# Another split of the wide group's value products over four steps of an attention loop

## The chip, the cores and the metric

One core of one Trainium2 chip runs the whole kernel. The metric is the device time of one execution in microseconds. Times of an engine, a line or a step come from one profiled execution.

## The reference

Two blocks of a transformer on x of 2 x 1024 tokens with 128 channels. Each block adds attention of the normalised x, then a feed-forward layer of the normalised x. The change touches attention alone; both attentions are causal, with heads of 64 channels.

```python
q, k, v = (heads of inputs @ W)            # layer 0: 32 query heads on 16 key heads; layer 1: 16 on 16
scores = einsum('bhqd,bhkd->bhqk', q, k) / 8 + bias      # bias: a slope per head in layer 0, none in layer 1
attn = softmax(where(causal, scores, -inf))
out = einsum('bhqk,bhkd->bhqd', attn, v)                 # the value products
x = x + out.reshape(B, S, heads * 64) @ W_out
```

## The kernel before

Attention runs over units: a unit is one batch and one pair of heads, 32 units in layer 0 and 16 in layer 1. A unit has eight query tiles of 128 queries, and its sequence is cut into eight key tiles of 128 keys. One step `s` of the loop starts one query tile; t is `s % 8`, the query tile in its unit. The query tiles 0 to 3 of a unit form the narrow group (g = 0, four key tiles), the tiles 4 to 7 the wide group (g = 1, eight key tiles). Because attention is causal, query tile t needs key tiles 0 to t.

The engines share the work of a query tile like this, with semaphores between them:

- TensorE makes the scores of both heads (`scores`, line 445), into one PSUM area for each head. Six matmuls per chunk of up to 512 keys; from t = 4 on there are two chunks. The scores of step s wait for the reduction of step s - 1 of the same head (line 443), since there is one area for each head.
- VectorE reduces the scores of each head to `prob` and `neg_max` (`most`, line 585).
- ScalarE takes the exponential (line 528), VectorE the reciprocal of the row sums (line 605), POOL scales `prob` with it (line 398).
- Three steps later (`LAG`) TensorE transposes the scaled tile (`turn`, line 461) into PSUM banks, and ScalarE and VectorE move it to `PT` (lines 537 and 596).
- When the four query tiles of a group lie in `PT`, TensorE makes the value products (`values`, line 476): for each key tile one product for each head, accumulated in the bank `O` over the key tiles of the group. Each product shows as two matmuls in the trace, so that a key tile is four. Key tiles on the diagonal have fewer query columns: in the wide group key tiles 0 to 4 have 512 columns, 5 has 384, 6 has 256 and 7 has 128.
- After the last key tile ScalarE copies `O` to `o_sb` (line 562), TensorE multiplies with the output weights (`out`, line 489) and VectorE adds to x (line 614).

TensorE's order in a step is written out by hand (lines 495 to 510): the turn of tile s - 3 (first chunk), the scores of step s, the turn's second chunk if there is one, the output product if one is due, the projections of the next unit if due, and last the value products that `values_due` names. Each engine runs its own list of instructions in order.

`values_due(s)` (line 291) returns the group and the key tiles for the step. For the wide group of a unit the four parts come in the next unit's steps with t = 3, 4, 5 and 6; for the narrow group two parts come in the steps with t = 7 and t = 1. ScalarE's list asks the same function only for the last tile of a group, to place the copy of `O` (lines 557 to 562).

Of the kernel before, what the change touches and what calls it, by code (L numbers as in the profile page):

```python
# [202 lines left out]
class Attention:  # L203
# [87 lines left out]
    def values_due(self, s):  # L291

        e = s - LAG - 4
        q, part = e // 4, e % 4
        if not 0 <= q < self.n // 4 or (q % 2 == 0 and part % 2):
            return None, ()
        return q, (2 * part, 2 * part + 1) if q % 2 else (part, part + 1)

    def outed(self, s):
        for late in (7, 9):  # L300
# [865 lines left out]
```

How the kernel before makes its waits and increments, by code:

```python
def wait(eng, sem, value):  # L60
    if isinstance(value, int) and value <= 0:
        return
    eng.wait_ge(sem, value)
# [40 lines left out]
    def vector(self, dve, hi=None, lo=None, loaded=None):  # L105
# [2 lines left out]
        def then(ins):
            n[0] += 1
            ins.then_inc(self.dve_done, 1)
            dve.wait_ge(self.dve_done, n[0])
        for g in range(self.STEPS + 1):
            if g < self.STEPS:
                s = slice(g * LANES, (g + 1) * LANES)
                if loaded is not None:
                    dve.wait_ge(loaded[g], 16)
                nc.vector.reduce_sum(self.sum[:, s], x[:, s, :], axis=AX.X).then_inc(self.summed, 1)
            if g >= 1:
                s = slice((g - 1) * LANES, g * LANES)
                dve.wait_ge(self.summed, g)
                nc.vector.tensor_scalar(self.neg_mean[:, s], self.sum[:, s], -1.0 / C, None, ALU.mult)\
                    .then_inc(self.mean_ready, 1)
        def var(half):
            s = slice(half * NT // 2, (half + 1) * NT // 2)
            dve.wait_ge(self.squared, (half + 1) * self.STEPS // 2)
            nc.vector.tensor_scalar(self.var[:, s], self.squares[:, s], 1.0 / C, EPS, ALU.mult, ALU.add)\
                .then_inc(self.var_ready, 1)
# [1 line left out]
        def scale(half):  # L132
            s = slice(half * NT // 2, (half + 1) * NT // 2)
            dve.wait_ge(self.std_ready, half + 1)
            then(nc.vector.reciprocal(self.rstd[:, s], self.std[:, s]))
```

## Time and profile before

| what | before |
|---|---|
| median of 3 runs | 1588.3 us |
| lowest and highest | 1584.54 and 1594.88 us |
| the profiled execution | 1587.68 us, of which its span 1585.8 us |
| TensorE busy | 1456.6 us (92%) |
| VectorE busy | 1136.3 us (72%) |
| ScalarE busy | 1091.9 us (69%) |
| POOL busy | 617.1 us (39%) |

The span goes from the first to the last instruction of the profiled execution. An engine's busy time is the time in which at least one of its instructions is shown running; for TensorE the ends of the matmuls are modelled. PE is TensorE, DVE is VectorE, ACT is ScalarE.

### The profile page before, as it was taken

Reading aid. Unit: us, or ns where it says so; the run is one execution under the profiler, and the core shown is the slowest. Engines: PE = TensorE matmul, PEld = TensorE weight load, DVE = VectorE, ACT = ScalarE, POOL = GpSimd, SP = SyncE. Lnnn points to the kernel's source line nnn. Section 1 sums busy time; section 2 is a strip of 40 time slices with the busy share of each in tenths; the row PEclk is TensorE's granted clock in tenths of the full one; section 3 lists DMA queues with packets and bytes.
Section 4 is the critical chain, followed back from the end, with each engine's and each line's share of the span. In section 5 each row is a group of like instructions: output and inputs, shape, how many; then the busy total and the mean of one; then the engine's idle time right before and its main releaser. Section 6 shows DMA issues by size and latency. Waiting matters only on the chain. (4 is left out here: it accounts for less than half of the span.)

```text
span 1585.8 us, 39035 instructions
## 1 busy us (share of the span) xinstructions
PE 1456.6 (92%) x14462; PEld 956.5 (60%) x14462; DVE 1136.3 (72%) x3007; ACT 1091.9 (69%) x2610; POOL 617.1 (39%) x868
## 2 busy tenths in 40 slices
PE   5899999999999999999999996877999999999993
PEld 4566666666666666666666664555666666666652
DVE  5677777777777777777777775356777777777763
ACT  4777777777777777777777775246777777777753
POOL 2344444444444444444444432013444444444430
PEclk9999999999999999999999998979999999999995
DMA  1000000000000000000000000000000000000000
GB/s 50 5 2 7 7 2 7 7 1 7 7 2 7 7 7 2 7 7 2 7 7 1 4 2 16 7 17 5 1 7 7 2 6 7 2 7 3 1 2 28
DMA packets 19440, 10.99 MB, mean 7 GB/s; under 512 B 7849, under 2 KB 18994, under 8 KB 19250
## 3 DMA queue, kind: packets, MB, share of 16 engines
q1 hardware_dynamic: 19250, 8.47, 2.0%
q8 instruction: 118, 1.93, 0.5%
q14 instruction: 72, 0.59, 0.1%
HBM read 7.41 MB, written 1.05 MB: 5 GB/s over the span
## 5 line engine op out<-in xcount | busy, mean ns | idle before, releaser
L398 POOL TENSOR_SCALAR a_prob<-a_prob,a_recip 128x128 f32<-128x128 f32 (+7 forms) x768 | 567.5, 752 | 846.9 <-DVE a_recip L605 846.9
L528 ACT ACTIVATE a_prob<-a_prob,a_neg_max 128x128 f32<-128x128 f32 (+7 forms) x768 | 593.3, 773 | 167.0 <-DVE a_neg_max L585 160.9
L585 DVE CUSTOM_DVE_ANT_0 a_prob<-scores,a_rel 128x128 f32<-128x128 f32 (+7 forms) x768 | 550.0, 754 | 139.8 <-PE scores L445 134.1
L476 PE MATMUL O<-a_PT,a_V 128*64 128x512 f32 (+3 forms) x2304 | 433.8, 498 | 0.0
L461 PE MATMUL TP<-ident,a_prob 64*128 64x64 f32 x4616 | 367.6, 231 | 14.1 <-ACT a_PT L537 7.9
L461 PEld LDWEIGHTS TP<-ident,a_prob 64*128 64x128 f32 x4616 | 278.7, 138 | 162.9 <-issue 121.5
L445 PE MATMUL scores<-a_Kh,a_Qh 64*128 64x512 f32 (+3 forms) x1152 | 277.2, 391 | 30.0 <-DVE a_neg_max L585 27.1
L596 DVE COPY a_PT<-TP 128x512 f32<-128x512 f32 (+3 forms) x384 | 211.4, 551 | 61.6 <-PE TP L461 61.6
L537 ACT ACTIVATE a_PT<-TP 128x512 f32<-128x512 f32 (+3 forms) x385 | 188.5, 490 | 96.0 <-PE TP L461 51.8
L461 PE MATMUL PJ<-ident,a_prob 64*128 64x64 f32 x2296 | 237.5, 231 | 8.6 <-ACT a_PT L537 3.9
L476 PEld LDWEIGHTS O<-a_PT,a_V 128*64 128x64 f32 x2304 | 140.2, 136 | 171.4 <-issue 124.5
L445 PE MATMUL scores<-a_Kl,a_Qh 64*128 64x512 f32 (+3 forms) x1152 | 236.4, 349 | 0.0
L461 PEld LDWEIGHTS PJ<-ident,a_prob 64*128 64x128 f32 x2296 | 180.1, 138 | 82.8 <-issue 59.3
L445 PE MATMUL scores<-a_Kh,a_Ql 64*128 64x512 f32 (+3 forms) x1152 | 228.8, 344 | 0.0
L445 PEld LDWEIGHTS scores<-a_Kh,a_Qh 64*128 64x128 f32 x1152 | 139.9, 190 | 61.5 <-DVE a_neg_max L585 44.8
L528 ACT ACTIVATION_READ_ACCUMULATOR a_prob<-a_prob,a_neg_max 128x1 f32 x768 | 147.2, 192 | 0.0
L445 PEld LDWEIGHTS scores<-a_Kh,a_Ql 64*128 64x128 f32 x1152 | 133.4, 185 | 12.1
L445 PEld LDWEIGHTS scores<-a_Kl,a_Qh 64*128 64x128 f32 x1152 | 129.7, 186 | 8.2
L596 DVE COPY a_PT<-PJ 128x384 f32<-128x384 f32 (+2 forms) x192 | 106.0, 552 | 31.2 <-PE PJ L461 31.2
L537 ACT ACTIVATE a_PT<-PJ 128x512 f32<-128x512 f32 (+3 forms) x191 | 93.1, 488 | 46.9 <-PE TP L461 40.4
L572 DVE TENSOR_TENSOR a_Kl<-scores,a_Kh 128x512 fp32r<-128x512 f32 x96 | 66.4, 692 | 66.6 <-ACT a_Kh L519 66.6
L519 ACT ACTIVATE a_Kh<-scores 128x512 fp32r<-128x512 f32 x96 | 57.4, 598 | 58.5 <-PE scores L427 58.4
(137 smaller groups left out, 1376.8 us busy)
## 6 DMA issues: line engine op xcount, KB each, us to landing
x<-L_attn_inputs SPq DMA_DIRECT2D x4, 256.0 KB, 4.3
a_raw<-L_attn_W_qkv SPq DMA_DIRECT2D x16, 64.0 KB, 2.0
a_raw<-L_attn_W_qkv SPq DMA_DIRECT2D x32, 32.0 KB, 1.9
a_w_o<-L_attn_W_out SPq DMA_DIRECT2D x16, 64.0 KB, 1.8
out<-x SPq DMA_DIRECT2D x1, 1024.0 KB, 6.0
a_wv<-L_attn_W_qkv SPq DMA_DIRECT2D x1, 512.0 KB, 6.2
a_wv<-L_attn_Wv SPq DMA_DIRECT2D x1, 512.0 KB, 3.7
a_raw<-L_attn_Wq SPq DMA_DIRECT2D x8, 64.0 KB, 2.2
```

Of the source, the lines that this page charges most:

```text
L398: nc.gpsimd.tensor_scalar(p, p, self.recip[:, h, e % 4:e % 4 + 1], 0.0, ALU.mult, ALU.add)\
L445: mm = nc.tensor.matmul(core.S[h][:, k0:k1], q[rows, :], k[rows, 0:k1 - k0], start=(i == 0), stop=(i == 2))
L461: mm = nc.tensor.transpose(self.bank(rs[half])[:, col:col + D], self.prob[h][e % 4][rows, k * P:(k + 1) * P], core.ident[rows, rows])
L476: mm = nc.tensor.matmul(core.O[h * D:(h + 1) * D, lo:512], self.V[:, b * QT + k, j * D:(j + 1) * D], self.PT[g][:, h, k, lo:512], start=(k ...
L519: nc.scalar.activation(self.split_of(u, m)[0][:], core.S[m % 2][:, 512:1024], ACT.Copy)\
L528: nc.scalar.activation(p[:, 0:nk], p[:, 0:nk], ACT.Exp, bias=self.neg_max[:, h, e % 4:e % 4 + 1], scale=-1.0, accum_out=self.row_sum[:, h, ...
L537: nc.scalar.activation(self.PT[t // 4][:, :, 4 * c:4 * c + nk, q0:q0 + D], self.bank(r)[:, 0:2 * nk * D].rearrange("p (h k q) -> p h k q", ...
L572: nc.vector.tensor_tensor(lo[:], core.S[m % 2][:, 512:1024], hi[:].bitcast(F32), ALU.subtract)\
L585: nc.vector.tensor_tensor_reduce(out=self.prob[h][s % 4][:, 0:nk], in0=core.S[h][:, 0:nk], in1=self.rel[:, SEQ - nk:SEQ], scale=-slope / 8 ...
L596: nc.vector.tensor_copy(self.PT[t // 4][:, :, 4 * c:4 * c + nk, q0:q0 + D], self.bank(r)[:, 0:2 * nk * D].rearrange("p (h k q) -> p h k q" ...
```

## The change

The wide group's key tiles are split in another way over the same four steps: 0 and 1 in the step with t = 3, 2 alone with t = 4, 3 and 4 with t = 5, and 5 to 7 with t = 6. Before, each of the four steps had two key tiles. The narrow group's parts stay, and the order of the key tiles stays.

```diff
@@ values_due
         if not 0 <= q < self.n // 4 or (q % 2 == 0 and part % 2):
             return None, ()
-        return q, (2 * part, 2 * part + 1) if q % 2 else (part, part + 1)
+        return q, (range(0, 2), range(2, 3), range(3, 5), range(5, 8))[part] if q % 2 else (part, part + 1)
```

## Rows read from the trace of the kernel before

**Rows 1.** The page: busy time and share by engine; TensorE's granted clock in 40 slices.

```profile
PE 1456.6 (92%) x14462; PEld 956.5 (60%) x14462; DVE 1136.3 (72%) x3007; ACT 1091.9 (69%) x2610; POOL 617.1 (39%) x868
...
PEclk9999999999999999999999998979999999999995
```

**Rows 2.** Windows in both loops: stretch, length, busy by engine, granted clock, DMA.

```profile
110.00:960.00 850.00, 824.90 (x8633) 535.36 (x8634) 645.99 (x1712) 625.41 (x1476) 372.06 (x530) 1.00 0.02 5
...
1080.00:1500.00 420.00, 404.04 (x4209) 263.35 (x4209) 318.96 (x852) 309.53 (x733) 177.79 (x246) 1.00 0.02 4
```

**Rows 3.** TensorE's waits (total us, times, longest), and one in layer 1's timeline.

```profile
PE scores L445 <- DVE a_neg_max L585: 27.1, 58, 0.5
...
1212.95 0.50 PE L445 MATMUL scores<-a_Kh,a_Qh 64*128 64x512 f32 x1 [0.48 <-DVE a_neg_max L585]
```

**Rows 4.** Windows of one unit's steps: 5, 7, and all eight summed.

```profile
519.76:523.15 3.39, 3.39 (x44) 1.96 (x40) 2.48 (x6) 2.33 (x5) 1.01 (x3) 1.00 0.00 0
...
525.88:530.72 4.84, 4.36 (x48) 2.49 (x43) 3.76 (x7) 4.14 (x8) 1.80 (x2) 1.00 0.00 0
...
sum 28.73, PE 27.88 PEld 18.14 DVE 21.86 ACT 21.17 POOL 13.43; mean PE 3.48 PEld 2.27 DVE 2.73 ACT 2.65 POOL 1.68
```

**Rows 5.** Timeline, TensorE, same unit: start, length, instruction, count, idle before.

```profile
517.50 1.94 PE L476 MATMUL O<-a_PT,a_V 128*64 128x512 f32 x8
519.37 0.27 PE L461 MATMUL PJ<-ident,a_prob 64*128 64x64 f32 x1
...
519.76 0.48 PE L445 MATMUL scores<-a_Kh,a_Qh 64*128 64x512 f32 x2
...
520.98 1.72 PE L476 MATMUL O<-a_PT,a_V 128*64 128x512 f32 x8
522.63 0.27 PE L461 MATMUL TP<-ident,a_prob 64*128 64x64 f32 x1
...
523.15 0.48 PE L445 MATMUL scores<-a_Kh,a_Qh 64*128 64x512 f32 x2
...
524.55 0.87 PE L476 MATMUL O<-a_PT,a_V 128*64 128x256 f32 x8
525.36 0.71 PE L461 MATMUL TP<-ident,a_prob 64*128 64x64 f32 x16
525.88 0.48 PE L445 MATMUL scores<-a_Kh,a_Qh 64*128 64x512 f32 x1
526.83 0.50 PE L445 MATMUL scores<-a_Kh,a_Qh 64*128 64x512 f32 x1 [0.48 <-DVE a_neg_max L585]
...
527.41 0.62 PE L445 MATMUL scores<-a_Kh,a_Qh 64*128 64x512 f32 x2
527.64 0.62 PE L445 MATMUL scores<-a_Kl,a_Qh 64*128 64x512 f32 x2
```

**Rows 6.** Timeline, VectorE, same unit: the reductions of steps 4 to 7.

```profile
517.61 0.82 DVE L585 CUSTOM_DVE_ANT_0 a_prob<-scores,a_rel 128x640 f32<-128x640 f32 x1 [0.58 <-PE scores L445]
...
518.36 0.82 DVE L585 CUSTOM_DVE_ANT_0 a_prob<-scores,a_rel 128x640 f32<-128x640 f32 x1
...
521.98 0.95 DVE L585 CUSTOM_DVE_ANT_0 a_prob<-scores,a_rel 128x768 f32<-128x768 f32 x1
...
525.68 1.09 DVE L585 CUSTOM_DVE_ANT_0 a_prob<-scores,a_rel 128x896 f32<-128x896 f32 x1
...
528.53 1.23 DVE L585 CUSTOM_DVE_ANT_0 a_prob<-scores,a_rel 128x1024 f32<-128x1024 f32 x1 [1.08 <-PE scores L445]
```

**Rows 7.** Timeline, POOL, same unit: the scaling of tile 2.

```profile
516.95 1.16 POOL L398 TENSOR_SCALAR a_prob<-a_prob,a_recip 128x384 f32<-128x384 f32 x2
```

**Rows 8.** Timeline, ScalarE, same unit: the copy of O, and step 7's exponential.

```profile
526.84 0.58 ACT L562 ACTIVATE a_o_sb<-O 128x512 f32<-128x512 f32 x1
...
529.79 1.15 ACT L528 ACTIVATE a_prob<-a_prob,a_neg_max 128x1024 f32<-128x1024 f32 x1 [0.70 <-DVE a_neg_max L585]
```

**Rows 9.** Groups of instructions by form: value matmuls of 512 columns.

```profile
L476 PE MATMUL O<-a_PT,a_V 128*64 128x512 f32 x1152 | 288.6, 609 | 0.0
```

## The prediction

> **What bounds the kernel now.** I read the page first: the TensorE row stands at 92% of the span, far above the other engines, and in a long stretch of each of the two attention loops it is busy 97% and 96% at a granted clock of 1.00 (824.90 of 850 us, 404.04 of 420 us) [rows 1, 2]. So the matmuls of a unit have to be issued in any order; what a new order can win is only the time in which TensorE stands still. Second, the list of waits: inside the loops the one TensorE wait that comes back in nearly every unit is on line 445, scores waiting for `neg_max` (58 times, up to 0.5 us) [rows 3]. Third, the timeline of one unit, engine by engine, to see in which step that wait falls. I call a step by its query tile t (0 to 7), as the change does. In the unit shown, step 4 ends and step 5 starts at 519.76, step 6 starts at 523.15, step 7 at 525.88; the unit's eight steps sum to 28.73 us, and 48 such units would be 1379 of the 1585.8 us [rows 4, 5].
>
> In step 7 the first head's first score matmul starts at 525.88 and the second head's only at 526.83 [rows 5]. VectorE's reduction of step 6 for the second head ran from 525.68 to 526.77 (1.09 us) [rows 6]; 0.06 us later TensorE goes on. So 0.95 us of TensorE goes here. In steps 5 and 6 the scores start at 519.76 and 523.15, after the reductions they need have ended (518.36 + 0.82 = 519.18; 521.98 + 0.95 = 522.93) [rows 5, 6]: there VectorE is done 0.58 and 0.22 us before TensorE needs it. The cover is uneven: step 4 has more work behind its scores than VectorE's reductions need, step 6 has too little. The same 0.48 us of shown idle time stands in a unit of the second layer (1212.95) [rows 3].
>
> How the 0.95 is measured is a choice. The row shows 0.48 us idle, because the first head's lone matmul is drawn as 0.48 us long; two matmul pairs of its shape with nothing between them start 0.23 us apart (527.41, 527.64), though each is drawn as 0.62 [rows 5]. I therefore take starts, not ends. The Trainium skill, "Perfetto Trace Analysis", section "Tensor Engine Instruction (MATMUL, LD_WEIGHTS)", says that the end shown for a matmul is computed from its size and not observed; by the idle column alone one would say that 0.48 us per unit is to be won and that a stop of 0.33 us in step 5 is free, which would be 46 x 0.48 = 22 us.
>
> **The change, term by term.** Nothing is added or removed: the same 32 wide value matmuls per unit run, in the same key order, in the same four places of TensorE's queue; the accumulation still ends in step 6. Two tiles move. Key tile 3 (512 columns) goes from step 4 to step 5, past the turn of tile 2 and the scores of step 5. Key tile 5 (384 columns) goes from step 5 to step 6, past the turn of tile 3 and the scores of step 6. No DMA and no POOL or SP instruction moves, and no other engine waits for a single key tile: ScalarE waits for the last one alone (line 559).
>
> Price of a tile, from value group to next transpose, start to start [rows 5]: 512+512 columns 519.37 - 517.50 = 1.87 us; 512+384 columns 522.63 - 520.98 = 1.65 us; 256+128 columns 525.36 - 524.55 = 0.81 us. All three are eight matmuls, so columns set the price: 1.06 us for 640 columns more, 0.85 us for a 512 tile, 0.64 us for a 384 tile, and some 0.17 us per group which stays in each step.
>
> Step 4: TensorE is done 0.85 us sooner, so the scores of step 5 are ready at 519.76 - 0.85 = 518.91. The first head's reduction ended at 517.61 + 0.82 = 518.43, so it may start. The second head's ended at 519.18; with the 0.06 us of step 7 it starts at 519.24. TensorE executes in order, so everything queued behind (the rest of the scores, value tiles 3 and 4, the turn of tile 3) waits with it: a new stop of 0.33 us. Net for the scores of step 5: 519.24 - 519.76 = -0.52 us. This term does not need the price of the lone tile, which no row shows: half of 1.87 would be 0.93, the columns say 0.85, and both reach 519.24 through the same reduction. POOL's scaling for the turn of tile 2 ends at 516.95 + 1.16 = 518.11 [rows 7], before that turn would start (518.52).
>
> Step 5: the value group becomes 512+512 in place of 512+384. Both forms are in the rows: 1.87 - 1.65 = +0.22, by columns +0.21. I take 0.21: the scores of step 6 stand at -0.52 + 0.21 = -0.31, at 522.84. Step 5's reductions follow their scores, so the second head's ends at 522.93 - 0.52 = 522.41: no stop there.
>
> Step 6: the reduction shifts with its scores by -0.31, and ends at 526.46. The value group has three tiles of 768 columns, twelve matmuls, a form no row shows. By columns it costs 0.81 + 0.64 = 1.45 us, and TensorE is ready for step 7 at 525.88 - 0.31 + 0.64 = 526.21. It then still stops for the second head until 526.52. So step 7 moves from 526.83 to 526.52: -0.31 us, and the stop that is left, 0.31 us, is a cushion for the unknown price. The other bound counts matmuls: 12/8 of the dearer 1.65 is 2.48 us, which would make TensorE late by 0.73 us. I take the columns, since eight matmuls at 0.81 and eight at 1.87 cannot be priced by number.
>
> After step 7 everything hangs on its scores: VectorE stood idle 1.08 us before the reduction of step 7 [rows 6], and ScalarE 0.70 us before the exponential after it [rows 8], so they move along. ScalarE copies O at 526.84, 0.31 earlier 526.53; the last value matmul is then issued before 525.7, so that copy, and the move of tile 4 behind it on ScalarE's queue, is not held up. If it were, the cover is 0.8 us.
>
> Sum: 0.31 us per unit. The moved products run beside the next unit's steps, so the first unit of each layer gains nothing, and the last group of each layer runs where no scores are left: 31 + 15 = 46 units (the 1152 value matmuls of 512 columns are 24 in each of 48 units [rows 9]). 46 x 0.31 = 14.3 us. The profiled execution took 1587.68 us (a span of 1585.8 and 1.9 around it), 0.6 below the median shown: 1588.3 - 14.3 = 1574.0.
>
> **Rivals.**
> 1. *No new stop in step 5.* The scores of step 5 would gain all of 0.85, step 6 0.64, step 7 0.64: 46 x 0.64 = 29 us, 1559. For it: the first head's reduction is in time by 0.48. Against: the second head's is not, by 0.33, and step 7 shows that TensorE holds there.
> 2. *Given back later, no change.* If another chain paced steps 7 to 2, the 0.31 would reappear as a wait there: 1588. For it: ScalarE is busy 4.14 of step 7's 4.84 us [rows 4]. Against: its 0.70 idle is a wait for step 7's reduction, and per unit no engine but TensorE comes near 28.73 us (VectorE 21.86) [rows 4, 8].
> 3. *The three-tile group is dear, slower.* Place: step 6. It decides from 1.45 + 0.31 (cushion) + 0.31 (gain) = 2.07 us on. At 2.48 step 7 starts 0.73 late of 526.52, 0.42 later than now: 46 x 0.42 = 19 us, 1607. For it: matmuls of 256 and 128 columns have a larger share of fixed time. Against: eight of them took 0.81.
> 4. *The clock falls.* Two short stops per unit replace one long one. If each new stop put step 5 at the lower of the two clock levels (1.2 for 2.4 GHz), its 3.39 us would double: 46 x 3.39 = 156 us, 1730 after the gain. It decides from 0.31 us per unit on, a tenth of step 5 at that level. Against: step 7, with a stop of 0.95 us, has a granted clock of 1.00, and so has the whole loop [rows 2, 4]. The Trainium skill, "TensorE: Matmul & The Clock Gate", section "A second HAM failure mode: psum-queue depth-cycling", says that frequent short idling between groups of matmuls can make the clock swing; by that rule this rival would be the case, and the trace, with a longer stop per unit and no fall, does not agree.
>
> **How the numbers follow.** Forecast 0.80, rival 1 0.05, rival 2 0.09, rival 3 0.04, rival 4 0.02. A measurement of this kernel tells about 1% (15.9 us) from no change; the forecast, 0.90%, lies just inside. The runs spread from 0.24% below to 0.41% above their median, so of the forecast's 0.80 I put 0.30 beyond 1% and 0.50 within. Faster 0.30 + 0.05 = 0.35; same 0.50 + 0.09 = 0.59; slower 0.04 + 0.02 = 0.06. Range: the forecast's own, 1574 less and plus that spread (1570 to 1580), widened by gains of 0.25 to 0.40 us per unit where the two unseen groups differ a little from their columns (11.5 to 18.4 us): 1567 to 1583. Left out are rivals 1 to 4, 0.20.
>
> **What would show it.** Right: in step 7 the second head's first score matmul starts 0.3 us after the first head's, not 0.95; a new such pair in step 5, 0.33 us apart; the lone-tile group takes about 1.02 us to the next transpose, the three-tile one about 1.45; a unit lasts 28.4 us; granted clock 1.00. Wrong: the three-tile group over 1.76 us (cushion gone), step 5's pair close together (rival 1), a unit of 28.7 us with longer waits after step 7 (rival 2), or a clock under 1.00 in the loop.

## The result and the profile after

The changed kernel takes 1576.49 us (median of 14 runs, 1574.59 to 1584.72), the kernel before 1586.95 us (14 runs). The ratio is 0.9935 with a 95% interval from 0.9919 to 0.9952, so the change wins 10.3 us, between 7.6 and 12.9. The forecast was a gain of 14.3 us and a time of 1574.0; the time lies in the range and within 1%, the gain is smaller than forecast.

Where it comes from is read first in 30 whole units of layer 0, from the first score matmul of unit 1 to that of unit 31. Columns of these windows: stretch, its length, busy time of PE, PEld, DVE, ACT and POOL with counts, granted clock, share of the DMA engines, GB/s. The second line of each fence is the first unit of layer 1. The kernel before:

```profile
71.82:932.74 860.92, 835.21 (x8760) 543.43 (x8755) 654.81 (x1740) 634.80 (x1501) 377.03 (x536) 1.00 0.02 5
1080.41:1102.61 22.20, 18.64 (x169) 12.64 (x169) 16.38 (x46) 16.33 (x40) 7.59 (x12) 1.00 0.01 1
```

The changed kernel:

```profile
71.97:925.15 853.18, 841.95 (x8758) 550.71 (x8755) 652.76 (x1740) 630.66 (x1501) 376.90 (x536) 1.00 0.02 5
1071.43:1099.13 27.70, 24.61 (x168) 17.08 (x169) 16.65 (x46) 16.52 (x40) 7.58 (x12) 0.72 0.00 1
```

A unit takes 853.18 / 30 = 28.44 us in place of 28.70: 0.26 us less, in 46 units 11.9 us. That lies in the measured interval. The two profiled executions differ by less, 1587.68 - 1579.75 = 7.9 us, chiefly because the first unit of layer 1 took 5.5 us longer at a granted clock of 0.72. That unit has no moved product; more traces (below) show that its length differs between executions of one kernel.

The steps 4 to 7 of one unit and the sum of its eight steps (windows of the changed kernel), to be held against [rows 4]:

```profile
512.51:515.07 2.56, 2.56 (x35) 1.55 (x31) 1.72 (x4) 1.51 (x4) 1.77 (x3) 1.00 0.04 10
515.07:519.05 3.98, 3.98 (x44) 2.21 (x40) 2.75 (x9) 2.71 (x7) 1.63 (x3) 1.00 0.00 0
519.05:522.42 3.37, 3.37 (x48) 2.31 (x43) 2.54 (x4) 2.23 (x4) 1.32 (x2) 1.00 0.02 5
522.42:526.62 4.20, 4.20 (x48) 2.49 (x43) 3.14 (x7) 3.50 (x8) 1.80 (x2) 1.00 0.00 0
...
sum 28.47, PE 28.10 PEld 18.38 DVE 21.79 ACT 21.02 POOL 13.42; mean PE 3.51 PEld 2.30 DVE 2.72 ACT 2.63 POOL 1.68
```

Step 5 grew from 3.39 to 3.98, step 6 from 525.88 - 523.15 = 2.73 to 3.37, and step 7 shrank from 4.84 to 4.20 [rows 4, 5]. Step 4 lost 0.86 us: from its value group to the next scores it was 519.76 - 517.50 = 2.26 and is 515.07 - 513.67 = 1.40 (lines below). The steps that nothing moved into or out of kept their length: steps 0 to 3 take 4.27, 2.94, 4.13 and 3.02 us, and took 4.27, 2.93, 4.13 and 3.02. TensorE's timeline of the same unit answers [rows 5] (start, length, instruction, count, idle time before it; TP and PJ are banks that the turn fills):

```profile
513.67 1.08 PE L476 MATMUL O<-a_PT,a_V 128*64 128x512 f32 x4
514.68 0.27 PE L461 MATMUL PJ<-ident,a_prob 64*128 64x64 f32 x1
...
515.07 0.84 PE L445 MATMUL scores<-a_Kh,a_Qh 64*128 64x512 f32 x2
515.41 0.49 PE L445 MATMUL scores<-a_Kl,a_Qh 64*128 64x512 f32 x1
...
516.66 1.94 PE L476 MATMUL O<-a_PT,a_V 128*64 128x512 f32 x8
518.53 0.27 PE L461 MATMUL TP<-ident,a_prob 64*128 64x64 f32 x1
...
519.05 0.48 PE L445 MATMUL scores<-a_Kh,a_Qh 64*128 64x512 f32 x2
...
520.45 1.52 PE L476 MATMUL O<-a_PT,a_V 128*64 128x384 f32 x12
521.90 0.71 PE L461 MATMUL TP<-ident,a_prob 64*128 64x64 f32 x16
522.42 0.81 PE L445 MATMUL scores<-a_Kh,a_Qh 64*128 64x512 f32 x2
522.74 0.72 PE L445 MATMUL scores<-a_Kl,a_Qh 64*128 64x512 f32 x2
```

In step 5 the line at 515.07 holds both heads' first matmuls. Started together, such a pair is drawn 0.48 us long (519.05); here it is 0.84, so that they no longer start together. The first head's next matmul, which stands right behind the second head's first, starts at 515.41: a stop of 0.34 us. In step 7 the same pattern is 522.42 and 522.74, with 0.81 us for the pair: 0.32 us, down from 0.95. It is the length of the pair that tells; the next matmul alone does not, since it also comes 0.32 us later where there is no stop (e6 below). By the single matmuls of the trace the second head starts 0.34 us behind the first in step 5 and 0.31 us in step 7, in every one of the 30 units. VectorE's second-head reductions of steps 4 and 6 say why (its timeline, answering [rows 6]):

```profile
514.53 0.82 DVE L585 CUSTOM_DVE_ANT_0 a_prob<-scores,a_rel 128x640 f32<-128x640 f32 x1
...
521.58 1.09 DVE L585 CUSTOM_DVE_ANT_0 a_prob<-scores,a_rel 128x896 f32<-128x896 f32 x1
```

514.53 + 0.82 = 515.35 and 521.58 + 1.09 = 522.67; TensorE goes on 0.06 to 0.07 us after each. The list of waits would mislead here. It answers [rows 3] with:

```profile
PE scores L445 <- DVE a_neg_max L585: 5.3, 13, 0.5
```

It fell from 27.1 us to 5.3 as if the stops were gone. A stop shorter than the 0.48 us that a lone matmul is drawn does not show as idle at all; start-to-start it is there, twice in a unit. A third stop, 0.24 us before the second head's scores of step 0, is as invisible and stands in every unit of both kernels.

### The profile page after: what moved, and what is told of

It reads as the page before. It is cut to its first block and busy times, and to the rows that moved or that the text cites. A ratio compares the mean times of both kernels' runs of the same rounds, so it can differ in the third digit from the quotient of the medians.

```text
span 1578.0 us, 39035 instructions
## 1 busy us (share of the span) xinstructions
PE 1472.3 (93%) x14462; PEld 972.2 (62%) x14462; DVE 1132.9 (72%) x3007; ACT 1085.4 (69%) x2610; POOL 616.6 (39%) x868
## 5 line engine op out<-in xcount | busy, mean ns | idle before, releaser
L445 PE MATMUL scores<-a_Kh,a_Qh 64*128 64x512 f32 (+3 forms) x1152 | 299.7, 395 | 8.1 <-DVE a_neg_max L585 5.3
L445 PE MATMUL scores<-a_Kl,a_Qh 64*128 64x512 f32 (+3 forms) x1152 | 263.0, 355 | 0.0
L445 PE MATMUL scores<-a_Kh,a_Ql 64*128 64x512 f32 (+3 forms) x1152 | 245.1, 345 | 0.0
L445 PEld LDWEIGHTS scores<-a_Kh,a_Qh 64*128 64x128 f32 x1152 | 157.2, 190 | 40.2 <-DVE a_neg_max L585 19.7
L445 PEld LDWEIGHTS scores<-a_Kh,a_Ql 64*128 64x128 f32 x1152 | 151.6, 186 | 11.7
L445 PEld LDWEIGHTS scores<-a_Kl,a_Qh 64*128 64x128 f32 x1152 | 143.7, 187 | 7.0
```

Source lines behind the costliest of these rows:

```text
L445: mm = nc.tensor.matmul(core.S[h][:, k0:k1], q[rows, :], k[rows, 0:k1 - k0], start=(i == 0), stop=(i == 2))
```

## Experiments

One theory stood against two rivals. The reduction theory is that of the forecast: a step's scores start when TensorE is free or 0.06 us after the reduction of the second head, whichever is later, and everything behind them in TensorE's order moves along. The rivals were that only cover (work for TensorE while VectorE reduces) beside tile 6 counts, and that the part of the forecast gain that did not arrive was handed back in later steps or to the clock.

**Key tile 5 alone** moves from step 5 to step 6 (e1), and **key tile 3 alone** from step 4 to step 5 (e2):

```diff
-        return q, (2 * part, 2 * part + 1) if q % 2 else (part, part + 1)
+        return q, (range(0, 2), range(2, 4), range(4, 5), range(5, 8))[part] if q % 2 else (part, part + 1)   # e1
+        return q, (range(0, 2), range(2, 3), range(3, 6), range(6, 8))[part] if q % 2 else (part, part + 1)   # e2
```

> Key tile 5 alone moves from step 5 to step 6 (0 and 1, 2 and 3, 4, 5 to 7). Reduction theory (a step's scores start when TensorE is free, or 0.06 us after the reduction of the second head has ended, whichever is later): step 5's value group falls by 0.64 us, but the second head's reduction of step 5 leaves only 0.17 us of that, so a stop of 0.48 us stands ahead of step 6, and the out-of-step heads after it cost 0.03 us. A unit gains 0.13 us, 46 units 6 us: ratio 0.996 to the kernel before, a unit of 28.6 us. Rival, cover theory (only step 6 was short of cover, and whatever is put there is won): a unit gains 0.64 us, 29 us, ratio 0.981.

> Key tile 3 alone moves from step 4 to step 5 (0 and 1, 2, 3 to 5, 6 and 7). Reduction theory: the scores of step 5 win 0.85 - 0.34 - 0.04 = 0.49 us, step 5's value group then costs 0.85 us more, the stop of 0.95 us in step 7 stays: a unit loses 0.37 us, 46 units 17 us, ratio 1.011, unit 29.07 us. Rival (a product costs the same wherever it stands, the new stop is shadow of the first head's matmul): no change, ratio 1.000.

Measured: e1 0.9968 (0.9956 to 0.9981), e2 1.0119 (1.0091 to 1.0147). The same 30 units, windows of e1 and then of e2:

```profile
72.11:928.45 856.34, 845.07 (x8759) 549.73 (x8755) 652.77 (x1740) 630.78 (x1501) 376.91 (x536) 1.00 0.02 5
```

```profile
73.94:945.71 871.77, 846.21 (x8758) 550.85 (x8755) 651.82 (x1740) 630.73 (x1501) 376.76 (x536) 1.00 0.02 5
```

A unit takes 28.54 us in e1 (expected 28.6) and 29.06 us in e2 (expected 29.07). TensorE's timeline of step 6 in e1, then of step 7 in e2:

```profile
520.45 0.98 PE L445 MATMUL scores<-a_Kh,a_Qh 64*128 64x512 f32 x2
```

```profile
533.75 0.48 PE L445 MATMUL scores<-a_Kh,a_Qh 64*128 64x512 f32 x1
534.71 0.49 PE L445 MATMUL scores<-a_Kh,a_Qh 64*128 64x512 f32 x1 [0.48 <-DVE a_neg_max L585]
```

So the reduction theory holds for each half by itself. Tile 5 beside tile 6 wins little alone, 0.15 us, because a stop opens ahead of step 6: 0.98 us for a pair that takes 0.48 where it starts together is a stop of about 0.48 us. Tile 3's move alone loses 0.36 us, because step 5 then carries the work and the stop in step 7 stays, 534.71 - 533.75 = 0.96. Only together do they give 0.26. Cover theory (0.981 for e1) falls.

**A head's product to fill the new stop** (e3): the second head's product of key tile 1 moves from step 3 to step 4.

```diff
-        return q, (range(0, 2), range(2, 3), range(3, 5), range(5, 8))[part] if q % 2 else (part, part + 1)
+        return q, (range(0, 3), range(3, 6), range(6, 10), range(10, 16))[part] if q % 2 else range(2 * part, 2 * part + 4)
...
-        def values(q, k):
+        def values(q, n):
...
+            k, h = n // 2, n % 2
...
-            for h in range(2):
```

> As the changed kernel, but the second head's product of key tile 1 moves from step 3 to step 4, so that steps 3 and 4 have three head products each (0 both heads and 1 first head; 1 second head and 2 both; 3 and 4; 5 to 7). Reduction theory: this fills the new stop of 0.34 us ahead of step 5 and makes none, since step 4 has 0.67 us to spare at its start. Step 4 to step 6 then stand 0.64 us earlier than in the kernel before, a stop of 0.31 us stays in step 7. A unit takes 28.06 us, 0.64 less than before and 0.38 less than the changed kernel; 46 units 29 us: ratio 0.9815. Rival (the shortfall against the forecast lies in the clock or in later steps that hand the gain back): the unit stays at 28.4 us, ratio 0.9935.

Measured: 1.0081 (1.0054 to 1.0107), slower, which neither the theory nor the rival had expected. The windows of the 30 units, and TensorE's timeline of step 4:

```profile
71.33:937.79 866.46, 855.50 (x8760) 550.69 (x8755) 655.90 (x1740) 634.09 (x1501) 377.15 (x536) 1.00 0.02 5
```

```profile
519.74 1.93 PE L476 MATMUL O<-a_PT,a_V 128*64 128x512 f32 x6
521.61 0.27 PE L461 MATMUL PJ<-ident,a_prob 64*128 64x64 f32 x1
```

Three head products, six matmuls, take 1.87 us, as much as the eight of two whole tiles [rows 5]. The two heads' products of a key tile run beside each other on TensorE, and a lone one takes the time of a pair: the split paid key tile 1 twice, 0.85 us per unit. That the unit is 0.18 us longer than before fits: 0.85 us more work, less 0.64 us by which the stop in step 7 shrank (from 0.95 to 0.31), leaves 0.21. The expectation's price of half a tile was wrong; the theory on the stops is not touched by it. The Trainium skill, "TensorEngine Tiling (Array Packing)", section "Key Properties", says that tiles of the array work independently and in parallel; this trace agrees, with six matmuls at the price of eight.

**The same fill by columns** (e5): both heads' products of key tile 1 are cut, and the last 256 query columns move from step 3 to step 4. **And all three steps levelled** (e6): 768, 768, 832 and 960 columns beside tiles 3 to 6. Of each entry the first number is the key tile, the others its columns:

```diff
+    WIDE = (((0, 0, 512), (1, 0, 256)), ((1, 256, 512), (2, 0, 512)), ((3, 0, 512), (4, 0, 512)), ((5, 128, 512), (6, 256, 512), (7, 384, 512)))   # e5
+    WIDE = (((0, 0, 512), (1, 0, 256)), ((1, 256, 512), (2, 0, 512)), ((3, 0, 512), (4, 0, 320)), ((4, 320, 512), (5, 128, 512), (6, 256, 512), (7, 384, 512)))   # e6
+    NARROW = (((0, 0, 512), (1, 128, 512)), None, ((2, 256, 512), (3, 384, 512)))
...
+        return q, self.WIDE[part] if q % 2 else self.NARROW[part]
...
+            for k, c0, c1 in tiles:
+                values(q, k, c0, c1)
```

> As the changed kernel, but the last 256 query columns of key tile 1 (both heads) move from step 3 to step 4: 768, 768, 1024 and 768 columns beside tiles 3 to 6. Unlike the head-wise split this keeps the two heads' products of a stretch side by side. Reduction theory: step 3 gives 0.43 us to step 4, which fills the new stop ahead of step 5 (0.34 us and 0.03 us behind it); step 3 has 0.67 us to spare, so no stop comes there; in step 7 0.31 us of stop stay. A unit takes 28.06 us in place of 28.44 (before: 28.70), 46 units 29 us: ratio 0.9815. Rival (two products that stand side by side are not to be cut without paying for them twice, or the gain is handed back in later steps): 28.4 us or more, ratio 0.9935 or above.

> 768, 768, 832 and 960 columns beside tiles 3 to 6: as the run before, and 192 columns of key tile 4 move from step 5 to step 6. Reduction theory: step 5 gives 0.11 of the 0.17 us that it had to spare, step 6 gets 0.96 us more than in the kernel before, which is all of the stop in step 7: TensorE is ready there as the second head's reduction ends. A unit takes 27.75 us, 0.95 less than before; 46 units 44 us: ratio 0.973. Rival (another chain paces the unit once TensorE's stops are gone): the unit stays near 28.06 us and a wait on ScalarE or POOL appears, ratio 0.98.

Measured: e5 0.983 (0.9785 to 0.9874), 1563.47 us; e6 0.9727 (0.968 to 0.9773), 1547.74 us. The windows of the 30 units of e5, then of e6 (in these two kernels lines behind 200 lie up to two further down):

```profile
71.91:914.24 842.33, 831.02 (x8879) 551.88 (x8875) 652.63 (x1740) 634.04 (x1501) 377.00 (x536) 1.00 0.02 5
```

```profile
71.60:902.95 831.35, 820.42 (x9000) 555.29 (x8995) 654.54 (x1740) 633.54 (x1501) 375.07 (x536) 1.00 0.02 5
```

Units of 28.08 us (expected 28.06) and 27.71 us (expected 27.75). The only difference between e5 and the changed kernel is 256 columns of one key tile, one step later, and it is worth 0.36 us per unit: the new stop ahead of step 5 with what hangs on it. In e6 the stop in step 7 is gone too. Its timeline, TensorE and then VectorE:

```profile
508.53 1.84 PE L477 MATMUL O<-a_PT,a_V 128*64 128x192 f32 x16
510.30 0.72 PE L463 MATMUL TP<-ident,a_prob 64*128 64x64 f32 x16
510.82 0.48 PE L447 MATMUL scores<-a_Kh,a_Qh 64*128 64x512 f32 x2
511.14 0.40 PE L447 MATMUL scores<-a_Kl,a_Qh 64*128 64x512 f32 x2
```

```profile
509.66 1.08 DVE L586 CUSTOM_DVE_ANT_0 a_prob<-scores,a_rel 128x896 f32<-128x896 f32 x1
```

The reduction ends at 510.74, TensorE is there at 510.82, and both heads start together (0.48 us for the pair, the next pair 0.32 us on). So the gain that the changed kernel leaves in the unit is not lost to the clock or to later steps; it stands in its stops of steps 5 and 7. e6 beats both kernels, the one before by 2.7%, the changed one by 1.8% as the medians stand.

**The next stop** (e7): as e6, and 128 columns of the narrow group's key tile 2 move from step 1 to step 7, where they stand ahead of the stop of 0.24 us that the second head's scores make in step 0.

```diff
-    NARROW = (((0, 0, 512), (1, 128, 512)), None, ((2, 256, 512), (3, 384, 512)))
+    NARROW = (((0, 0, 512), (1, 128, 512), (2, 256, 384)), None, ((2, 384, 512), (3, 384, 512)))
```

> As the run before, and of the narrow group's key tile 2 the first 128 columns move from step 1 to step 7. Reduction theory: the stop of 0.24 us in step 0 (second head's scores behind the reduction of step 7) is filled by 0.21 us; a unit takes 27.55 us, 47 units 10 us more than the run before: ratio 0.967. Rival (behind step 0's scores TensorE waits for ScalarE to empty a bank, and that wait ends no sooner): the unit is as long as in the run before, or the wait for a_PT grows by what the stop lost.

Measured: 0.9807 (0.9764 to 0.985), 1558.38 us, slower than e6. The rival holds. The steps 7, 0 and 1 of a unit, windows of e6 and then of e7:

```profile
510.82:514.68 3.86, 3.86 (x47) 2.33 (x43) 2.88 (x5) 3.16 (x7) 1.79 (x2) 1.00 0.00 0
514.68:518.93 4.25, 4.18 (x51) 3.35 (x48) 2.98 (x12) 3.20 (x9) 2.02 (x2) 1.00 0.10 29
518.93:521.86 2.93, 2.70 (x49) 2.00 (x46) 2.78 (x10) 2.71 (x8) 2.27 (x3) 1.00 0.11 26
```

```profile
514.77:518.85 4.08, 4.08 (x52) 2.62 (x47) 3.10 (x7) 3.38 (x8) 1.80 (x2) 1.00 0.00 0
518.85:523.10 4.25, 3.98 (x53) 3.26 (x48) 2.95 (x10) 3.09 (x9) 2.01 (x2) 1.00 0.11 31
523.10:526.04 2.94, 2.63 (x48) 2.06 (x46) 2.77 (x10) 2.72 (x8) 2.30 (x3) 1.00 0.13 28
```

Step 7 grew by the 0.22 us, and neither step 0 nor step 1 gave it back. TensorE's waits (us in total, times, longest), e6 and then e7:

```profile
PE TP L463 <- ACT a_PT L538: 7.8, 34, 0.6
```

```profile
PE TP L463 <- ACT a_PT L538: 16.7, 67, 0.6
PEld TP L463 <- POOL a_prob L400: 15.6, 44, 0.8
```

In the unit shown, e7's two new waits are these, in step 0 and in step 1 (PEld is TensorE's weight load):

```profile
519.72 0.46 PE L463 MATMUL TP<-ident,a_prob 64*128 64x64 f32 x7 [0.27 <-ACT a_PT L538]
```

```profile
525.77 0.13 PEld L463 LDWEIGHTS TP<-ident,a_prob 64*128 64x128 f32 x1 [0.23 <-POOL a_prob L400]
```

Behind step 0's scores stands the second part of the turn, which waits until ScalarE has emptied a bank; ScalarE can empty it only after the first part, which the added columns in step 7 had pushed back. ScalarE starts that move 514.92 - 510.82 = 4.10 us after the first scores of step 7 in e6, and 519.07 - 514.77 = 4.30 us in e7. The stop at the scores was a shadow of that wait. And in step 1 the missing columns uncovered a wait for POOL's scaling (44 times up to 0.8 us; 18 times in e6).

**Both heads wait together** (e4): in steps 5 and 7 of the changed kernel the first head's scores wait for the second head's reduction too.

```diff
-                            wait(pe, self.maxed, 2 * (s - 1) + h + 1)
+                            wait(pe, self.maxed, 2 * (s - 1) + (2 if t in (5, 7) else h + 1))
```

> The changed kernel, but in steps 5 and 7 the first head's scores too wait for the second head's reduction, so that the two heads start together after the stop. Theory that heads out of step cost the missing 0.035 us: in step 5 the scores end 1.285 us after the second head's first matmul, as in the kernel before, in place of 1.32; a unit is 0.03 to 0.05 us shorter than in the changed kernel (28.40), some 2 us in all, which only the trace can tell. Rival (the stop itself makes the matmuls behind it slower): 1.32 us stay, and the unit stays at 28.44.

One execution took 1577.14 us, which alone tells nothing of 2 us. The windows of the 30 units and TensorE's timeline of step 5:

```profile
75.10:927.29 852.19, 833.19 (x8761) 543.38 (x8755) 652.13 (x1736) 629.94 (x1499) 374.95 (x536) 1.00 0.02 5
```

```profile
518.11 0.50 PE L445 MATMUL scores<-a_Kh,a_Qh 64*128 64x512 f32 x2
518.45 0.40 PE L445 MATMUL scores<-a_Kl,a_Qh 64*128 64x512 f32 x2
...
519.35 1.94 PE L476 MATMUL O<-a_PT,a_V 128*64 128x512 f32 x8
```

The unit falls to 28.41 us as expected, but not for the reason given. From the second head's first score matmul to the value group it is 1.24 us here, 516.66 - 515.41 = 1.25 in the changed kernel and 520.98 - 519.76 = 1.22 before [rows 5]. So heads out of step cost at most 0.01 of the 0.03 us, and even that is not shown: in e2, whose heads are as far out of step in step 5 as the changed kernel's, it is 1.24 on the mean of the 30 units. The rest stays with the stop. The second pair follows 0.34 us after the first here, 0.32 us in e6 without a stop. Where the rest of the 0.03 us per unit came from is spread over several steps and was not traced to one.

**The clock at the start of layer 1** (e8, e9: the kernel before; e10: the changed kernel, each unchanged):

> The kernel before, unchanged, for one more trace. Theory that the clock at the start of layer 1 differs from execution to execution: the first unit of layer 1 takes anything from 22.2 us (clock 1.00, as in the first trace of this kernel) to 28 us (clock 0.50 for some 11 us, as in the trace of the changed kernel). Rival (the change itself brings the low clock there): 22.2 us again.

> The kernel before, unchanged, a third trace: as for the second, 22 to 28 us for the first unit of layer 1 by the theory, 22.2 us by the rival.

> The changed kernel, unchanged, for a second trace. By the theory the first unit of layer 1 takes 22 to 28 us, and need not be 27.7 us again; by the rival 27.7 us. By both a unit in the loop takes 28.44 us in layer 0.

Windows of the first unit of layer 1, of e8, e9 and e10 in turn:

```profile
1082.37:1106.57 24.20, 20.62 (x168) 13.96 (x169) 16.46 (x46) 16.41 (x40) 7.60 (x12) 0.89 0.01 1
```

```profile
1079.11:1101.24 22.13, 18.57 (x169) 12.56 (x169) 16.36 (x46) 16.30 (x40) 7.54 (x12) 1.00 0.01 1
```

```profile
71.54:924.81 853.27, 842.02 (x8759) 550.80 (x8755) 652.78 (x1740) 630.71 (x1501) 376.95 (x536) 1.00 0.02 5
1068.95:1091.16 22.21, 18.64 (x168) 12.57 (x169) 16.39 (x46) 16.30 (x40) 7.58 (x12) 1.00 0.01 1
```

24.20, 22.13 and 22.21 us: the kernel before has it too, and the changed kernel can be without it. So the theory holds in that the unit differs between executions of one kernel, and the change does not bring 27.7 us every time. That the change has no part in it is not shown. The same unit took 27.65, 26.07, 24.22, 26.02, 27.69, 27.70 and 24.45 us in the traces of e1 to e7: over 24 us in eight of the nine traces of kernels with another split (these seven and the two of the changed kernel), and in one of three of the kernel before. And in all seven kernels that were timed against it, the median lies 1.4 to 3.8 us above what 46 units would give, e6 for one at 41.5 us won in place of 46 x 0.986 = 45.3. Whether another split brings the low clock more often at that place stays open. The first line of e10 repeats the changed kernel's units, 853.27 against 853.18.

## Why the prediction was right, and where its size was off

*The bound and the place of the loss* held. Step 7's stop went from 0.95 to 0.32 us (forecast 0.31), and no other wait took its place but the one forecast.

*Step 4* held: the lone tile took 514.68 - 513.67 = 1.01 us (forecast 1.02), the second head's reduction ended 0.06 us before TensorE went on, and the stop was 0.34 us (forecast 0.33).

*Step 5* was mis-sized. The forecast took the scores behind the stop to be as quick as before; they took 0.03 us longer to the value group (1.25 against 1.22). The value group itself cost what was forecast, 518.53 - 516.66 = 1.87.

*Step 6* held: the three-tile group took 521.90 - 520.45 = 1.45 us, to the hundredth, so columns and not the number of matmuls set the price, and rival 3 falls (by its own numbers its 0.73 and 0.42 us are 0.72 and 0.41, still 19 us).

*The sum* failed by that term: step 5 grew by 0.59 us where 0.33 + 0.21 = 0.54 were forecast, 0.03 of it the tail and a hundredth each the stop and the value group. So a unit wins 0.26 us in place of 0.31. 46 x 0.26 = 11.9 us lies in the measured interval of 7.6 to 12.9, 46 x 0.31 = 14.3 does not. Of the 4.0 us between 14.3 and the measured 10.3 the units account for 2.4; the other 1.6 lie outside them, within the interval, and are not traced. That the time came nearer than the gain, 2.5 us off in place of 4.0, is luck: the forecast started from 1588.3, the median of 3 runs, and that of 14 is 1586.95. A net gain that is the small difference of large terms, here -0.86, +0.59, +0.64 and -0.64, is off by a sixth when one of them is off by a tenth.

*Idle column or starts*: against the 11.9 us of the units, the sum by idle time, 22 us, is 1.8 times what came, and the sum by starts 1.2 times. The prediction did not use its own reading everywhere: it took the listed wait for the only one that comes back in nearly every unit, and passed over the 0.24 us in step 0. The change leaves that stop as it was, so the sum does not suffer.

*The rivals.* Rival 1 (no new stop) falls by the 0.34 us. Rival 2 (given back later) does not hold for this change, as the unchanged steps 0 to 3 and e5 and e6 show, but e7 shows the mechanism that it needs, one step further on. Rival 4 falls: the granted clock is 1.00 over the 30 units, with three stops per unit as with two (step 0's counted).

## What to carry to other kernels

Where one engine waits for another once per step, work moved between steps is worth what it fills ahead of one wait less what it uncovers at the other (tile 5 alone: 0.64 - 0.48 = 0.16 us, measured 0.15): write down for each step by how much the waiting engine is late or early, start to start, and level the work against that list; here levelling gave 2.7% where the coarse split gave 0.65%. Cut the filler in the direction that keeps products which run beside each other together. And before filling a stop, look at what is queued behind it: a stop in front of another wait was worth nothing in e7.

## What the runs showed of the hardware

- A lone head's product on half of TensorE's output columns costs as much as both heads' together: 1.87 us for six matmuls as for eight (e3).
- A stop has a tail. The pair behind it is followed 0.34 us later by the next, in place of 0.32, and the scores took 0.03 us longer to the value group.
- A stop of under 0.48 us ahead of a second matmul does not show as idle time: 27.1 us of listed waits became 5.3, while two stops of 0.34 and 0.32 us stood in every unit, beside the 0.24 us of step 0.
- The granted clock at the start of layer 1 differs between executions of one kernel: 22.13, 22.20 and 24.20 us for the same unit before the change, 22.21 and 27.70 us after. That alone moves a profiled execution of one kernel by up to 5.5 us, half of what this change is worth.
